# A graph network's last stage in unrolled groups of four blocks, with layer norm and stores in chunks

### What does this kernel compute?

```python
h = layernorm(x + first_layer(x, src, dst))
w = sigmoid(edge_attr @ Wa + ba)
msg = (relu(concat(h[src], h[dst], edge_attr) @ W1 + b1) @ W2 + b2) * w
out = layernorm(h + (h + segment_sum(msg, src)))
# layernorm: (v - mean) / sqrt(var + 1e-5), over the 128 features
```

### Which lines change?

`finish` is written anew. Blocks go in 25 groups of four, all unrolled in the program. TensorE turns the sums straight from the accumulator (no copy first), four into one PSUM bank, and ScalarE copies four turned blocks with one instruction. Four PSUM banks hold products. All rows of h are loaded at the start by seven DMAs into the place where the result is made, and VectorE adds a group of four with one instruction. VectorE's steps are interleaved: in turn t it adds h to group t, the bias to group t-1, takes the statistics of group t-2 and the moments of group t-3. Square root, reciprocal, normalisation and store go in five chunks of five groups. The normalisation moves from VectorE to ScalarE, as `rstd * y + shift`, with the shift computed by VectorE.

```diff
def finish(c):
 
     nc = c.nc
...
+    FOUR, CHUNK = 4, 5
+    GROUPS_F = -(-NB // FOUR)
+    CHUNKS = GROUPS_F // CHUNK
+    assert CHUNKS * CHUNK == GROUPS_F
+    HB = 14
+    s_h, s_t, s_tc, s_m = c.sems("f_h_in", NB // HB), c.sem("f_turned"), c.sem("f_turned_copied"), c.sem("f_products")
+    s_a, s_y, s_st, s_ag = c.sem("f_added"), c.sem("f_y"), c.sem("f_stats"), c.sem("f_moments")
+    s_var, s_std, s_rec, s_nm = c.sem("f_var"), c.sem("f_std"), c.sem("f_rstd"), c.sem("f_shift")
     s_o, s_out = c.sem("f_norm"), c.sem("f_out")
...
+    y = c.p3_flat[:, 0:NB * D].rearrange("p (b d) -> p b d", d=D)
+    sums_t = [c.part(n * FOUR * P, FOUR * P) for n in range(2)]
+    top = 2 * FOUR * P
+    stats = [c.part(top + n * 32, 6 * FOUR).rearrange("p (j k) -> p j k", k=6) for n in range(2)]
+    top += 64
+    mv = c.part(top, 2 * NB).rearrange("p (b k) -> p b k", k=2)
+    rstd, shift = c.part(top + 2 * NB, NB), c.part(top + 3 * NB, NB)
+    turned, product = c.bank[0:2], c.bank[2:6]
+    blocks = lambda g: range(FOUR * g, min(FOUR * (g + 1), NB))
+    upto = lambda g: min(FOUR * (g + 1), NB)
+    chunk = lambda k: slice(FOUR * CHUNK * k, min(FOUR * CHUNK * (k + 1), NB))
     with nc.Block() as block:
         @block.sync
         def _(sp):
...
+            for k in range(NB // HB):
+                sp.dma_start(y[:, k * HB:(k + 1) * HB, :],
+                             c.h_dram[k * HB * P:(k + 1) * HB * P, :].rearrange("(b p) d -> p b d", p=P)).then_inc(s_h[k], 16)
+            for k in range(CHUNKS):
+                b = chunk(k)
+                sp.wait_ge(s_o, b.stop)
+                whole = min(b.stop, NB - 1)
+                sp.dma_start(c.out[b.start * P:whole * P, :].rearrange("(b p) d -> p b d", p=P),
+                             y[:, b.start:whole, :]).then_inc(s_out, 16)
+            sp.dma_start(c.out[(NB - 1) * P:N, :], y[0:LAST, NB - 1, :]).then_inc(s_out, 16)
+            sp.wait_ge(s_out, 16 * (CHUNKS + 1))
 
         @block.tensor
         def _(pe):
...
+            def transposes(g):
+                if g >= 2:
+                    pe.wait_ge(s_tc, g - 1)
+                for j, b in enumerate(blocks(g)):
+                    last = nc.tensor.transpose(turned[g % 2][:, j * P:(j + 1) * P], c.acc[:, b, 0:D], c.ident)
+                last.then_inc(s_t, 1)
+
+            for g in range(2):
+                transposes(g)
+            for g in range(GROUPS_F):
+                pe.wait_ge(s_tc, g + 1)
+                if g >= 4:
+                    pe.wait_ge(s_a, g - 3)
+                for j, b in enumerate(blocks(g)):
+                    last = nc.tensor.matmul(product[g % 4][:, j * D:(j + 1) * D], sums_t[g % 2][:, j * P:(j + 1) * P],
+                                            c.weight(W_2), start=True, stop=True, skip_group_check=True)
+                last.then_inc(s_m, 1)
+                if g + 2 < GROUPS_F:
+                    transposes(g + 2)
 
         @block.scalar
         def _(act):
...
+            def normalise(g):
+                k = g // CHUNK
+                act.wait_ge(s_nm, k + 1)
+                for b in blocks(g):
+                    nc.scalar.activation(y[:, b, :], y[:, b, :], ACT.Identity, scale=rstd[:, b:b + 1],
+                                         bias=shift[:, b:b + 1]).then_inc(s_o, 1)
+
+            def root(k):
+                act.wait_ge(s_var, k + 1)
+                nc.scalar.activation(rstd[:, chunk(k)], rstd[:, chunk(k)], ACT.Sqrt).then_inc(s_std, 1)
+
+            done = 0
+            for g in range(GROUPS_F):
+                act.wait_ge(s_t, g + 1)
+                if g >= 2:
+                    act.wait_ge(s_m, g - 1)
+                n = len(blocks(g)) * P
+                nc.scalar.copy(sums_t[g % 2][:, 0:n], turned[g % 2][:, 0:n]).then_inc(s_tc, 1)
+                if g >= 12 and (g - 12) % CHUNK == 0:
+                    root((g - 12) // CHUNK)
+                if g >= 15:
+                    normalise(done)
+                    done += 1
+            for k in range((GROUPS_F - 1 - 12) // CHUNK + 1, CHUNKS):
+                while done < CHUNK * k:
+                    normalise(done)
+                    done += 1
+                root(k)
+            while done < GROUPS_F:
+                normalise(done)
+                done += 1
 
         @block.vector
         def _(dve):
...
+            def add_h(g):
+                b = blocks(g)
+                dve.wait_ge(s_m, g + 1)
+                for k in range(b.start // HB, (b.stop - 1) // HB + 1):
+                    dve.wait_ge(s_h[k], 16)
+                nc.vector.scalar_tensor_tensor(
+                    y[:, b.start:b.stop, :], y[:, b.start:b.stop, :], 2.0,
+                    product[g % 4][:, 0:len(b) * D].rearrange("p (b d) -> p b d", d=D), ALU.mult, ALU.add).then_inc(s_a, 1)
+
+            def add_b2(g):
+                dve.wait_ge(s_a, g + 1)
+                for b in blocks(g):
+                    nc.vector.scalar_tensor_tensor(y[:, b, :], c.b2[:, :], c.acc[:, b, D:D + 1], y[:, b, :],
+                                                   ALU.mult, ALU.add).then_inc(s_y, 1)
+
+            def take_stats(g):
+                dve.wait_ge(s_y, upto(g))
+                if g >= 2:
+                    dve.wait_ge(s_ag, upto(g - 2))
+                for j, b in enumerate(blocks(g)):
+                    nc.vector.bn_stats(stats[g % 2][:, j, :], y[:, b, :]).then_inc(s_st, 1)
+
+            def moments(g):
+                dve.wait_ge(s_st, upto(g))
+                for j, b in enumerate(blocks(g)):
+                    nc.vector.bn_aggr(mv[:, b, :], stats[g % 2][:, j, :]).then_inc(s_ag, 1)
+                if g % CHUNK == CHUNK - 1:
+                    k = g // CHUNK
+                    dve.wait_ge(s_ag, upto(g))
+                    nc.vector.tensor_scalar(rstd[:, chunk(k)], mv[:, chunk(k), 1], 1e-5, None, ALU.add).then_inc(s_var, 1)
+
+            def invert(k):
+                dve.wait_ge(s_std, k + 1)
+                nc.vector.reciprocal(rstd[:, chunk(k)], rstd[:, chunk(k)]).then_inc(s_rec, 1)
+                dve.wait_ge(s_rec, k + 1)
+                nc.vector.scalar_tensor_tensor(shift[:, chunk(k)], mv[:, chunk(k), 0], -1.0, rstd[:, chunk(k)],
+                                               ALU.mult, ALU.mult).then_inc(s_nm, 1)
+
+            for t in range(GROUPS_F + 3):
+                if t < GROUPS_F:
+                    add_h(t)
+                if 0 <= t - 1 < GROUPS_F:
+                    add_b2(t - 1)
+                if 0 <= t - 2 < GROUPS_F:
+                    take_stats(t - 2)
+                if 0 <= t - 3 < GROUPS_F:
+                    moments(t - 3)
+                if t >= 11 and (t - 11) % CHUNK == 0 and (t - 11) // CHUNK < CHUNKS:
+                    invert((t - 11) // CHUNK)
+            for k in range((GROUPS_F + 2 - 11) // CHUNK + 1, CHUNKS):
+                invert(k)
 
 
 def build(nc, ins, out):
```

More of the change, by code:

```diff
@@ L1741, in finish @@
     nc = c.nc
[L1742 to L1748, removed]
-    s_o, s_out = c.sem("f_norm"), c.sem("f_out")
[L1750 to L1756, removed]
+    FOUR, CHUNK = 4, 5
[6 more added lines that the diff above has]
+    s_var, s_std, s_rec, s_nm = c.sem("f_var"), c.sem("f_std"), c.sem("f_rstd"), c.sem("f_shift")
+    s_o, s_out = c.sem("f_norm"), c.sem("f_out")
+    y = c.p3_flat[:, 0:NB * D].rearrange("p (b d) -> p b d", d=D)
[9 more added lines that the diff above has]
+    chunk = lambda k: slice(FOUR * CHUNK * k, min(FOUR * CHUNK * (k + 1), NB))
     with nc.Block() as block:
@@ L1759, in _ @@
         def _(sp):
[L1760 to L1768, removed]
@@ L1769, in _ @@
-            sp.wait_ge(s_out, 32)
+            for k in range(NB // HB):
[7 more added lines that the diff above has]
+                             y[:, b.start:whole, :]).then_inc(s_out, 16)
```

### What did one profiled run look like?

How to read it: one execution, slowest core, us unless ns; L and a number is a source line. 1 busy time by engine, 2 the same in 40 slices (tenths; PEclk the granted TensorE clock), 3 DMA queues, 4 the chain that set the end, 5 groups by cost and what they waited for, 6 DMA issues and landing times. The chain is left out here.

```text
span 14485.9 us, 317356 instructions
## 1 busy us (share of the span) xinstructions
PE 10556.1 (73%) x72077; PEld 8423.3 (58%) x72078; DVE 7488.2 (52%) x28446; ACT 3839.8 (27%) x10046; POOL 9837.9 (68%) x10445
## 2 busy tenths in 40 slices
PE   3666665666666666666777768689999999999961
PEld 2444444555555555555777765467777767777751
DVE  5444444333333333336777765356656656556644
ACT  0000001222222222220000004355555555555530
POOL 4777775777777777777777770267777767777740
PEclk8555556777787777788999989599999999999975
DMA  6722222333333333336777771133333353333351
GB/s 202 273 55 55 55 55 70 107 106 107 107 106 107 106 107 106 107 106 163 187 188 189 188 166 38 34 73 79 80 80 80 80 71 80 80 80 79 80 47 31
DMA packets 2182961, 1488.42 MB, mean 103 GB/s; under 512 B 1344360, under 2 KB 1972744, under 8 KB 2181125
## 3 DMA queue, kind: packets, MB, share of 16 engines
q0 software_dynamic: 387600, 800.47, 20.4%
q1 hardware_dynamic: 1751242, 565.87, 17.1%
q10 hardware_dynamic: 43942, 120.50, 2.3%
HBM read 1117.42 MB, written 480.14 MB: 110 GB/s over the span
## 5 line engine op out<-in xcount | busy, mean ns | idle before, releaser
L1637 POOL DMA_INDIRECT ring<-q_rows,small x3556 | 3360.4, 945 | 1205.2 <-issue 927.9
L992 POOL DMA_INDIRECT edges_a<-ring,small x1664 | 1596.8, 960 | 586.6 <-issue 505.7
L992 POOL DMA_INDIRECT edges_b<-ring,small x1664 | 1596.5, 959 | 507.1 <-issue 504.4
L1124 POOL DMA_INDIRECT ring<-in_x,ring x1664 | 1570.2, 944 | 536.9 <-issue 522.9
L746 POOL DMA_INDIRECT ring<-in_x,ring x1664 | 1570.0, 944 | 530.2 <-issue 487.6
L1677 PE MATMUL bank<-w,ring 64*128 64x129 f32 x7112 | 1743.3, 325 | 127.6 <-DVE ring L1591 105.6
L784 PE MATMUL bank<-ring 128*128 128x129 f32 x3328 | 1281.2, 492 | 758.1 <-DMA ring<-in_x,ring 546.7
L784 PEld LDWEIGHTS bank<-ring 128*128 128x128 f32 x3328 | 827.7, 310 | 1177.3 <-DMA ring<-in_x,ring 585.0
L923 PE MATMUL bank<-ident_b,ring 128*128 128x128 bf16 x3332 | 422.1, 266 | 1480.8 <-DVE ring L878 1480.8
L947 PE MATMUL bank<-p,ring 128*128 x6656 | 1347.0, 366 | 128.3 <-ACT ring L977 80.7
L1677 PEld LDWEIGHTS bank<-w,ring 64*128 64x128 f32 x7112 | 1057.1, 186 | 639.7 <-DVE ring L1591 312.1
(11 more groups left out here) (253 smaller groups left out, 21022.0 us busy)
## 6 DMA issues: line engine op xcount, KB each, us to landing
p<-edges_b SPq DMA_DIRECT2D x525, 262.0 KB
p<-edges_a SPq DMA_DIRECT2D x520, 262.0 KB
ring<-bonds_by_dst SPq DMA_DIRECT2D x3344, 32.0 KB
bonds_by_dst<-in_bond ACTq DMA_DIRECT2D x5, 20625.0 KB, 159.8
ring<-edges_a SPq DMA_DIRECT2D x1792, 33.0 KB
ring<-edges_b SPq DMA_DIRECT2D x1776, 33.0 KB
ring<-q_rows,small POOLq DMA_INDIRECT x3556
ring<-in_x,ring POOLq DMA_INDIRECT x3328
```

The source lines that it names most:

```text
L992: pool.indirect_dma_start(out=c.edges[s], out_offset=bass.IndirectOffsetOnAxis(ap=pos[:, k:k + 1], axis=0), in_=rec[:, k, :], in_offset=No ...
L1124: pool.indirect_dma_start(out=gath[:, at, 0:D], out_offset=None, in_=c.ins["x"], in_offset=bass.IndirectOffsetOnAxis(ap=ids[g][:, 0, k:k + ...
L1637: pool.indirect_dma_start(out=gath[:, k, 0:D], out_offset=None, in_=c.q_dram, in_offset=bass.IndirectOffsetOnAxis(ap=gidx[g][:, k % HALF:k ...
```

### How fast was the old version?

| what | us |
|---|---|
| median of three runs (14486.2 to 14518.42) | 14506.02 |
| the profiled execution's own time | 14487.43 |
| its span in the profile | 14485.9 |
| the last stage's first DMAs (rows of h) issued from | 14030.18 |
| last moments end, one addition to the variance begins at | 14405.73 |
| first normalisation begins at | 14407.48 |
| stores issued at | 14461.38 |

### What happened to the run time?

Change in run time: -2.5%.

The changed kernel takes 14134.58 us as the median of four runs (14132.44 to 14163.84), against 14500.44 us for the kernel before in the runs beside it: a ratio of 0.9752, with a 95% interval of 0.9735 to 0.9769. That is 365.9 us less.

The account below looks back on a forecast made before the run. The forecast took VectorE as the changed last stage's limit: 90 us for 25 groups, some 7 us ahead and 18 us behind, 115 us in all. That is 341 us less, giving 14,166 us, between 14,140 and 14,200.

Parts of the forecast that it names:

- no engine was full in the old stage: Last stage before the change, about 456 us: no engine full, each block a serial chain, VectorE idle 113.6 us for the product.
- VectorE would be the limit afterwards: Changed last stage: VectorE bounds it, with TensorE just below and ScalarE's copy and normalisations below both.
- The size of VectorE's part: VectorE's work over 25 groups in the changed last stage: 78 to 99 us, middle 90.
- a group of four: VectorE's sum, bias, statistics and moments for four blocks: 3.9 us summed plainly, 3.1 us with 0.07 us overlaps.
- TensorE "just below" VectorE: TensorE per group in the changed last stage: twelve passes, 3.0 us at the granted clock of 0.5.
- The part ahead: Start of the changed last stage: some 7 us for the first rows of h and the first group.
- The part behind: End of the changed stage: some 18 us for last moments, root, reciprocal, shift, 18 normalisations and last store.
- straight-line code would arrive too slowly: Last stage: about 320 vector instructions each wait 1.4 us for code; stage 470 us, kernel 14,520 us; chance of slower 0.02.

### Why was the prediction right in its direction and too cautious in its size?

The main cause of the measured outcome, 359.2 us off a last stage of 455.7 us, is that VectorE no longer waits inside a serial chain, neither for TensorE (131.3 us, the largest single part) nor for its own last step (39.0 us). Loop control (104.3 us) and an end that overlaps with the blocks (39.1 us) are separate causes. The runs took the parts one after the other, each with the ones above it in place; in another order the shares could differ:

- Writing the loops out took 104.3 us off (stage 351.4 us), 75.2 in the blocks and most of the rest in the normalisation.
- Turning the sums straight from the accumulator then took off another 131.3 us (stage 220.1 us), the largest part: VectorE's wait for TensorE's product fell from 98.1 to 3.4 us, and 22.4 us of copies went. VectorE's copy of the next block had stood between its last step and the product that it waited for.
- The rest of the new stage, but one block at a time and VectorE's steps in series, took off 88.6 us (stage 131.5 us): 53.1 in the vector part and 39.1 behind it, less 3.5 for a later first step. What gave how much of the 53.1 us was not separated.
- Interleaving VectorE's steps over four blocks took off 39.0 us (stage 92.5 us).
- Groups of four with chunks of twenty blocks, the form of the change, gave back 4.0 us (stage 96.5 us): the groups took 6.1 us off the vector part, and the end grew by 9.9 us.

Taken from the changed kernel alone, the chunks are worth 39.1 us: with one chunk the stage took 135.6 us. For the first two parts the whole kernel's medians say the same (103.9 and 132.2 us).

The forecast was 14,166 us (its own terms add up to 14,165), within 14,140 to 14,200; the median of 14134.58 us is 5.4 us below that range. The kernel before took 14506.02 us when the forecast was made and 14500.44 us in the runs beside the changed kernel; as a ratio to these, the result lies at the range's lower end. Step by step:

- That no engine was full in the old stage, and that a chain of waits held it, was right: with loops written out and sums turned straight, the same engines at nearly the same work (VectorE's copies of the sums left out) halved the stage (455.7 to 220.1 us). But the forecast did not name loop control, which was 104.3 us of this. That did not hurt its sum, as it built the new stage up from its own steps.
- That VectorE would be the limit afterwards was right. In the steady part of the changed kernel it waits for nothing, while TensorE stands 1.12 us of a group's 2.68 us for it.
- The size of VectorE's part was the step that failed: 90 us forecast, 68.7 us measured. The forecast put a group of four between 3.1 us (neighbours overlap) and 3.9 us (they don't) and took 3.6 us; measured were 2.68 us. Every border overlaps, those between different steps too, so the middle lay 0.5 us a group too high. The overlap was also sized too small: four instructions of 0.29 us in 0.87 us were read as 0.07 us each, but four have three borders, which makes 0.1 us. In the changed kernel a border gives 0.083 us, 13 in a group: (4 x 0.345 less 1.14) over 3 = 0.08 for the bias steps, and likewise for the others. And the lone durations of before were a little long (moments 0.182 against 0.153 us, statistics 0.294 against 0.279 us). The sum with the measured figures, 0.66 + 4 x (0.345 + 0.279 + 0.153) - 13 x 0.083 = 2.69 us, agrees with the group that was measured. The Trainium skill, "Perfetto Trace Analysis", section "Optimizing Scalar/DVE Operations", says that a profiled instruction latency is about twice the engine's own overhead, as the half in which the write is acknowledged overlaps with the next instruction. The trace agrees in kind, with 0.083 us at each border.
- TensorE "just below" VectorE, at 3.0 us a group, missed, because the forecast kept the clock of the old stage. From 14070 to 14100 of the changed kernel the granted clock was 0.98 and not 0.50 (0.95 to 1.00 on to 14120), eight passes took 1.13 us, and TensorE had room. The stage ahead of the last had shown both in the kernel before: eight passes of one shape took 2.03 us there, which the forecast took, and 7 us later 1.11 us, in a stretch at a granted clock of 1.00 (14024 to 14027; the row stands below this list). At 0.50, by the forecast's own 3.0 us a group against VectorE's 2.68, it would have been the limit; no run here held the clock down in groups of four, so that stays a sum.
- The part ahead was 5.9 us, close to the 7 us forecast. The part behind was 21.9 us and not 18: ScalarE first does the 20 normalisations of the chunk before (7.80 us), and the square root of the last chunk waits behind them, so that VectorE stands 7.6 us for it. The forecast had summed only the last chunk's own steps. A group costs ScalarE less than VectorE, some 2.1 us as an estimate (a copy of 0.58 us and four normalisations of 0.39 us), yet 38 of the 98 blocks were left when the last moments were done. The program lets it begin to normalise only at group 15, and it stood 2.95 us for the shift of the chunk before, which came from 14140.05 on, behind most of VectorE's other steps. In groups of one block, interleaved and with chunks of 14, VectorE stood 0.3 us for the last square root and this part was 12.0 us.
- That straight-line code would arrive too slowly did not happen: VectorE shows no gap in the steady part of the changed kernel, and with the loops written out alone the stage was shorter by 104.3 us.

The row of the kernel before that the forecast left aside, eight passes at 14025.27:

```profile
14025.27 1.11 PE L1699 MATMUL bank<-ring 128*128 128x129 f32 x8
```

The forecast saved 341 us, the stages show 359.2 us, the medians 365.9 us. The 7 us between these two lie within what the stages ahead of the last, the same in both kernels, vary by: in eight profiled executions the last stage began between 14030.18 and 14065.79.

### What carries over to other kernels?

When an engine is half idle in a chain of short steps, look first for the copy or the step that stands between its last result and the other engine's next job; taking it out was worth more here (131.3 us) than interleaving VectorE's steps (39.0 us) or grouping four blocks (6.1 us of the vector part, once the steps were interleaved). To price a stage that VectorE will fill with independent instructions, subtract one overlap for each border (0.083 us here), instead of adding the lone durations. Look at what an engine that works in order still has ahead of the last chunk: here ScalarE's 7.80 us of older normalisations were paid at the end.

### What did the runs show of the hardware that was not expected?

The order of VectorE's instructions matters with the same instructions and the same semaphores: one block at a time, 1.12 us a block in series and 0.72 us interleaved. A step that waits for the one right ahead starts 0.03 to 0.04 us after its end, one that doesn't starts 0.07 to 0.08 us before it. In series each instruction is also recorded as 0.01 to 0.02 us longer (0.272, 0.352, 0.294 and 0.182 us against 0.255, 0.341, 0.283 and 0.160). Three such borders and these lengths make up the 0.40 us a block. The Trainium skill, "VectorE: DVE Perf Modes", section "The DRAIN you can't avoid", reports eight copies as long with a semaphore after each as with one at the end, "the semaphore costs nothing extra here"; in these runs every one of these instructions increments a semaphore too, and interleaved they still overlap, so the trace agrees. It is the wait for the one right ahead that costs about 0.12 us a border.

TensorE's granted clock was not the same in kernels that differ only in VectorE's order. Windows (us, busy time and count of each engine, granted clock, DMA share, GB/s) of the changed kernel with groups of one, first interleaved and then in series:

```profile
14070.00:14100.00 30.00, 22.45 (x120) 14.06 (x118) 29.54 (x166) 23.77 (x81) 0.00 (x0) 1.00 0.24 71
```

```profile
14070.00:14100.00 30.00, 24.80 (x80) 15.81 (x78) 27.17 (x110) 17.45 (x55) 0.00 (x0) 0.50 0.10 32
```

The first runs at the higher of the two levels (2.4 GHz), the second at the lower (1.2 GHz), though TensorE is busy for most of the stretch in both (22.45 and 24.80 of 30 us). This is one execution of each, and what set the level is not shown. So the clock of the old stage was no guide for the new one: eight passes that took 2.03 us where the forecast read them took 1.13 us in the changed kernel.
